# First attention: projections as fp16 pairs, another order of the side work, and value copies on ScalarE

### What is the reference?

```python
def _L0_attn_ref(node_features, ln_gamma, ln_beta, W_qkv, W_gate, b_gate, W_final, b_final):
    H, D = (8, 32)
    x = node_features                     # (16, 1024, 64)
    normed = (x - mu) / jnp.sqrt(var + EPS) * ln_gamma + ln_beta
    qkv = normed @ W_qkv.T
    q, k, v = jnp.split(qkv, 3, axis=-1)
    q, k, v = (to_heads(q), to_heads(k), to_heads(v))
    gate = jax.nn.sigmoid(to_heads(x @ W_gate.T + b_gate))
    scores = jnp.einsum('bhid,bhjd->bhij', q, k) * D ** (-0.5)
    attn = jax.nn.softmax(scores, axis=-1)
    out = jnp.einsum('bhij,bhid->bhjd', attn, v) * gate
    out = out.transpose(0, 2, 1, 3).reshape(B, N, H * D)
    return x + out @ W_final.T + b_final
...
h = _L0_tok_ref(x, ...)                   # embedding and convolution
h = h + _L0_attn_ref(_layernorm(h), ...)  # the stage of the change
h = h + _L0_ffn_ref(_layernorm(h), ...)
h = h + _L1_attn_ref(_layernorm(h), ...)
h = h + _L1_ffn_ref(_layernorm(h), ...)
```

### What does the change do?

The activations after the transpose (`xT`) and the weights of the query, key, value and gate projections are split into fp16 high and low parts. The two parts of the activations are stacked over 128 partitions, and two fp16 matmuls (with the high and the low part of the weights, on both halves) replace one fp32 matmul over 64 partitions. The weights are first scaled by 64, which later scales take out again. GpSimd gets the events `high_x` and `low_x`, SyncE four more copies a batch, and `q` waits for them. The copies out of the high parts start as soon as the high part is there. The value copies out of PSUM go from VectorE to ScalarE. LAG goes from 8 to 10, and the event tables are changed.

```diff
-LAG = 8
+LAG = 10
+WSA = 64.0
...
-READER = {"score": "act", "q": "act", "k": "act", "gate": "act", "xT": "dve", "v": "dve", "proj": "dve"}
-
-OWN = {8: ("q", 1), 12: ("k", 1), 15: ("high_q", 1), 17: ("low_q", 1), 18: ("high_k", 1), 20: ("low_k", 1),
-       27: ("v", 1), 29: ("gate", 1)}
-
-PREV = {14: ("proj", 0), 34: ("proj", 1)}
-
-NEXT = {22: ("stage", 0), 25: ("base", 0), 32: ("xT", 0), 40: ("q", 0), 43: ("high_q", 0), 44: ("low_q", 0),
-        48: ("k", 0), 50: ("high_k", 0), 51: ("low_k", 0), 56: ("v", 0), 58: ("gate", 0)}
+READER = {"score": "act", "q": "act", "k": "act", "gate": "act", "xT": "dve", "v": "act", "proj": "dve"}
+
+OWN = {10: ("q", 1), 13: ("k", 1), 14: ("high_q", 1), 15: ("low_q", 1), 18: ("high_k", 1), 19: ("low_k", 1),
+       24: ("v", 1), 28: ("gate", 1)}
+
+PREV = {16: ("proj", 0), 37: ("proj", 1)}
+
+NEXT = {22: ("stage", 0), 26: ("base", 0), 33: ("xT", 0), 34: ("high_x", 0), 35: ("low_x", 0), 42: ("q", 0),
+        45: ("k", 0), 46: ("high_q", 0), 47: ("low_q", 0), 50: ("high_k", 0), 51: ("low_k", 0), 52: ("v", 0),
+        57: ("gate", 0)}
...
+                    if e.kind in ("high_x", "low_x"):
+                        part, halves = (hi[0], (LOWER, UPPER)) if e.kind == "high_x" else (lo[0], (UPPER, LOWER))
+                        sp.dma_start(n_st[halves[0], :], part[LOWER, :]).then_inc(x_stacked.sem, 16)
+                        sp.dma_start(y_st[halves[1], :], part[UPPER, :]).then_inc(x_stacked.sem, 16)
+                        continue
...
+                        if e.kind == "q" and e.n == 0:
+                            pe.wait_ge(x_stacked.sem, x_stacked.take(4 * 16))
...
-                            last = nc.tensor.matmul(tile[:, j * HALF:(j + 1) * HALF], weight[rows, col:col + P],
-                                                    xT[rows, j * HALF:(j + 1) * HALF], start=True, stop=True)
+                            cols = slice(j * HALF, (j + 1) * HALF)
+                            for n in range(2):
+                                last = nc.tensor.matmul(tile[:, cols], weight[n][:, col:col + P], stack[:, cols],
+                                                        start=(n == 0), stop=(n == 1))
...
-                            last = nc.tensor.matmul(tile[:, t * P:(t + 1) * P], xT[D:P, t * P:(t + 1) * P],
-                                                    w_n[D:P, col:col + P], start=True, stop=True)
-                        last.then_inc(item_done["dve"].sem, 1)
+                            for n in range(2):
+                                last = nc.tensor.matmul(tile[:, t * P:(t + 1) * P], n_st[:, t * P:(t + 1) * P],
+                                                        wn_hl[n][:, col:col + P], start=(n == 0), stop=(n == 1))
+                        last.then_inc(item_done["act"].sem, 1)
...
+            for full in (w_n, w_y):
+                nc.vector.tensor_scalar(full[:, :], full[:, :], WSA, None, ALU.mult).then_inc(w_chain.sem, 1)
+            dve.wait_ge(w_chain.sem, w_chain.take(3))
+            for full, (high, low) in ((w_n, wn_hl), (w_y, wy_hl)):
+                nc.vector.tensor_copy(high[:, :], full[:, :]).then_inc(w_chain.sem, 1)
+                dve.wait_ge(w_chain.sem, w_chain.take())
+                nc.vector.tensor_tensor(low[:, :], full[:, :], high[:, :], ALU.subtract).then_inc(w_scaled.sem, 1)
...
-                        elif e.kind == "v":
-                            nc.vector.tensor_copy(v_sb[e.n][:, :, :].rearrange("p t d -> p (t d)"),
-                                                  tile[:, :]).then_inc(free.sem, 1)
+                            dve.drain().then_inc(xT_ready.sem, 1)
...
+                    elif e.kind == "v":
+                        nc.scalar.activation(v_sb[e.n][:, :, :].rearrange("p t d -> p (t d)"), tile[:, :],
+                                             ACT.Copy).then_inc(free.sem, 1)
...
+                    elif e.kind == "high_x":
+                        pool.wait_ge(xT_ready.sem, xT_ready.take())
+                        nc.gpsimd.tensor_tensor(hi[0][:, :], xT[:, :], one[:, :].to_broadcast([P, T]),
+                                                ALU.mult).then_inc(pool_done.sem, 1)
+                        pool.wait_ge(pool_done.sem, pool_done.take())
+                        pool.sem_inc(split_done.sem, 1)
+                    elif e.kind == "low_x":
+                        nc.gpsimd.tensor_tensor(lo[0][:, :], xT[:, :], hi[0][:, :],
+                                                ALU.subtract).then_inc(split_done.sem, 1)
```

More of the change, by code:

```diff
@@ L97, in attention0_weights @@
     w = Weights(ctx, nc, "a0")
-    w.w_n = w.tensor("w_qkv", [P, 3 * HEADS * DH], (lambda t: t[LOWER, :], wqkv))
-    w.w_y = w.tensor("w_gate", [P, HEADS * DH], (lambda t: t[UPPER, :], wgate))
+    w.w_n = w.tensor("w_qkv", [P, 3 * HEADS * DH], (lambda t: t[UPPER, :], wqkv),
+                     (lambda t: t[LOWER, :], wqkv))
+    w.w_y = w.tensor("w_gate", [P, HEADS * DH], (lambda t: t[UPPER, :], wgate),
+                     (lambda t: t[LOWER, :], wgate))
     w.w_f = w.tensor("w_fin", [P, GROUPS, D], (whole, wfin.rearrange("(g p) o -> p g o", p=P)))
@@ L500, in prep_events @@
 def prep_events():
-    return [Event("stage"), Event("base"), Event("xT"), Event("q"), Event("high_q"), Event("low_q"),
+    return [Event("stage"), Event("base"), Event("xT"), Event("high_x"), Event("low_x"), Event("q"), Event("high_q"), Event("low_q"),
             Event("k"), Event("high_k"), Event("low_k"), Event("v"), Event("gate")]
@@ L560, in emit_attention0 @@
         xT = sb("xT", [P, T])
+        wn_hl = [sb(f"wn_{n}", [P, 3 * HEADS * DH], F16) for n in ("hi", "lo")]
+        wy_hl = [sb(f"wy_{n}", [P, HEADS * DH], F16) for n in ("hi", "lo")]
+        n_st = sb("n_stack", [P, T], F16)
+        y_st = sb("y_stack", [P, T], F16)
         split_in = [sb(f"split_in{i}", [P, T]) for i in range(2)]
@@ L594, in emit_attention0 @@
         staged = s("staged")
+        xT_ready = s("xT_ready")
+        x_stacked = s("x_stacked")
+        w_chain = s("w_chain")
         copied = s("copied")
@@ L613, in body @@
                 for e in events:
-                    if e.kind not in ("low_q", "low_k"):
+                    if e.kind[:4] not in ("high", "low_"):
                         continue
-                    i = 0 if e.kind == "low_q" else 1
+                    sp.wait_ge(split_done.sem, split_done.take())
+                    if e.kind in ("high_x", "low_x"):
[3 more added lines that the diff above has]
+                        continue
+                    i = 0 if e.kind[-1] == "q" else 1
                     stack = (q_st, k_st)[i][e.n]
-                    parts = ((hi[0], lo[0], hi[0]), (hi[1], hi[1], lo[1]))[i]
-                    sp.wait_ge(split_done.sem, split_done.take())
-                    for n, part in enumerate(parts):
+                    part = (hi if e.kind[:4] == "high" else lo)[i]
+                    for n in {"high_q": (0, 2), "low_q": (1,), "high_k": (0, 1), "low_k": (2,)}[e.kind]:
                         for h in range(HG):
@@ L623, in body @@
                                          part[h * DH:(h + 1) * DH, :]).then_inc(stacked[e.n].sem, 16)
-                split_done.settle(sp)
+                for q in (split_done,):
+                    q.settle(sp)
             turns(sp, body)
@@ L631, in _ @@
             w.wait(pe)
-            pe.wait_ge(w_scaled.sem, w_scaled.take())
+            pe.wait_ge(w_scaled.sem, w_scaled.take(2))
             def body(b, b_next, events):
-                unread = 0
                 for e in events:
@@ L645, in body @@
                             pe.wait_ge(out_free.sem, out_free.take())
+                        if e.kind == "q" and e.n == 0:
+                            pe.wait_ge(x_stacked.sem, x_stacked.take(4 * 16))
                         free = slot_free[e.slot_reader]
-                        unread += (READER[e.kind] == "dve") - (e.slot_reader == "dve")
                         pe.wait_ge(free.sem, free.take())
-                        if e.kind == "q" and e.n == 0 and unread:
-                            xT_read = slot_free["dve"]
-                            pe.wait_ge(xT_read.sem, xT_read.taken + unread)
                     if e.kind == "score":
@@ L679, in body @@
                         col = e.n * P + (HEADS * DH if e.kind == "k" else 0)
-                        weight, rows = (w_y, UPPER) if e.kind == "gate" else (w_n, LOWER)
+                        weight, stack = (wy_hl, y_st) if e.kind == "gate" else (wn_hl, n_st)
                         for j in range(2):
-                            last = nc.tensor.matmul(tile[:, j * HALF:(j + 1) * HALF], weight[rows, col:col + P],
-                                                    xT[rows, j * HALF:(j + 1) * HALF], start=True, stop=True)
+                            cols = slice(j * HALF, (j + 1) * HALF)
+                            for n in range(2):
```

(18 more changed lines are left out.)

### What did one profiled run look like?

How to read it: one execution, slowest core, us unless ns; L and a number is a source line. 1 busy time by engine, 2 the same in 40 slices (tenths; PEclk the granted TensorE clock), 3 DMA queues, 4 the chain that set the end, 5 groups by cost and what they waited for, 6 DMA issues and landing times. The chain is left out here.

```text
span 3100.3 us, 49133 instructions
## 1 busy us (share of the span) xinstructions
PE 2795.9 (90%) x18838; PEld 1120.9 (36%) x18838; DVE 2134.2 (69%) x3010; ACT 1939.4 (63%) x2843; POOL 1099.3 (35%) x1030
## 2 busy tenths in 40 slices
PE   6885999999999999999999669999997999999475
PEld 4442233333333333333333234444443554454221
DVE  3443988888988888888888855455444455555567
ACT  2233888888888888888889635555553434333153
POOL 5541332232233232233222234444443222222376
PEclk9995999999999999999999879999997999999688
DMA  7650111110111111111111011211210000000011
GB/s 192 178 149 21 42 39 27 37 41 22 39 41 30 30 41 29 32 41 34 27 41 35 7 56 56 78 60 62 76 56 0 1 0 0 0 0 0 7 54 48
DMA packets 81718, 133.74 MB, mean 43 GB/s; under 512 B 27202, under 2 KB 29379, under 8 KB 81667
## 3 DMA queue, kind: packets, MB, share of 16 engines
q1 hardware_dynamic: 69890, 91.09, 10.8%
q0 software_dynamic: 11776, 41.97, 4.7%
HBM read 77.93 MB, written 4.72 MB: 27 GB/s over the span
## 5 line engine op out<-in xcount | busy, mean ns | idle before, releaser
L717 DVE TENSOR_REDUCE nmax<-ring 128x1 f32<-128x1024 f32 x1024 | 1189.3, 1211 | 122.6 <-PE ring L654 121.5
L767 ACT ACTIVATE exps<-ring,nmax 128x1024 f32<-128x1024 f32 x1024 | 1140.3, 1114 | 201.8 <-DVE nmax L717 200.4
L668 PE MATMUL outT<-exps,vz 128*32 128x256 f32 x8192 | 640.6, 391 | 1.6 <-POOL vz L798 1.1
L654 PE MATMUL ring<-k_stack,q_stack 96*128 96x512 f16 x2048 | 619.0, 387 | 21.1 <-DMA k_stack<-split_lo 13.7
L798 POOL TENSOR_TENSOR vz<-v,rz 128x128 f32<-128x128 f32 x257 | 102.5, 399 | 1038.5 <-DVE rz L724 953.6
L1038 ACT ACTIVATE hid<-hps,b 128x1024 f32<-128x1024 f32 x256 | 283.2, 1113 | 219.9 <-PE hps L981 219.8
L668 PEld LDWEIGHTS outT<-exps,vz 128*32 128x32 f32 x8192 | 168.9, 108 | 419.2 <-issue 337.6
L1424 DVE TENSOR_SCALAR a<-sps 128x1024 f32<-128x1024 f32 x128 | 156.1, 1220 | 212.0 <-PE sps L1325 210.4
L1458 ACT ACTIVATE a<-a 128x1024 f32<-128x1024 f32 x128 | 135.3, 1057 | 253.5 <-DVE a L1424 253.5
L654 PEld LDWEIGHTS ring<-k_stack,q_stack 96*128 96x128 f16 x2048 | 120.7, 98 | 457.6 <-ACT exps L767 313.5
L991 PE MATMUL yps<-hid,w 128*64 128x512 f32 x1024 | 268.7, 603 | 13.2 <-ACT hid L1038 13.2
(11 more groups left out here) (233 smaller groups left out, 3555.2 us busy)
## 6 DMA issues: line engine op xcount, KB each, us to landing
wb<-m_spread SPq DMA_DIRECT2D x256, 128.0 KB, 3.0
q_stack<-split_hi SPq DMA_DIRECT2D x256, 64.0 KB, 2.0
k_stack<-split_hi SPq DMA_DIRECT2D x256, 64.0 KB, 2.0
q_stack<-split_lo SPq DMA_DIRECT2D x128, 64.0 KB, 2.0
k_stack<-split_lo SPq DMA_DIRECT2D x128, 64.0 KB, 2.0
out_h<-h SPq DMA_DIRECT2D x16, 256.0 KB
win<-in_table,idx POOLq DMA_INDIRECT x128, 3.9
w1f<-in_m_w SPq DMA_DIRECT2D x2, 512.0 KB
```

The lines of the kernel that those rows point to most:

```text
L654: last = nc.tensor.matmul(tile[:, j * HALF:(j + 1) * HALF], q_st[e.group][:, e.head, e.tile * P:(e.tile + 1) * P], k_st[e.group][:, e.head ...
L668: last = nc.tensor.matmul(outT[h * DH:(h + 1) * DH, quarter], vz[:, e.n % EG, h * DH:(h + 1) * DH], e_sb[:, e.n % EG, h, quarter], start=f ...
L717: nc.vector.tensor_reduce(nmax[:, e.head:e.head + 1], ring[e.slot][:, :], axis=AX.X, op=ALU.max, negate=True).then_inc(max_done.sem, 1)
L767: nc.scalar.activation(e_sb[:, k, e.head, :], tile[:, :], ACT.Exp, bias=nmax[:, e.head:e.head + 1], scale=1.0, accum_out=zsum[:, k, e.head ...
```

### How fast was the old version?

| | |
|---|---|
| median of 3 runs | 3097.99 us (3097.36 to 3102.77) |
| profiled execution's own time | 3103.21 us |
| span of the profile | 3100.3 us |
| TensorE matmul busy | 2795.9 us (90%) |
| VectorE busy | 2134.2 us (69%) |
| ScalarE busy | 1939.4 us (63%) |
| GpSimd busy | 1099.3 us (35%) |

### What did the forecast say?

TensorE was taken to bound the first attention at 90.1 us a batch. A batch 5.4 us shorter over 15.5 batches gives 84 us, less about 8 us before the first batch: net 76 us, 3,020 us, range 2,985 to 3,060.

### Did it help?

Run time went down by 2.2%.

The changed kernel takes 3028.56 us (median of 4 runs, 3026.23 to 3034.80), against 3097.68 us before: a ratio of 0.9776, 95% interval 0.9765 to 0.9788, about 69 us faster. It lies inside the predicted range and 8.6 us above the predicted 3,020 us.

What follows compares the result with a forecast made beforehand.

Steps and rivals of the forecast that it cites:

- The main cause: First attention: TensorE, busy 98.6%, bounds the batch; six fp16 projections a batch save 5.6 us.
- The work of each engine: First attention, a batch: TensorE falls to some 83.5 us, VectorE falls to 78.3, ScalarE rises to 81.5.
- A query, key or gate projection: TensorE, first attention: four fp16 matmuls of the same 512 columns cost 1.04 us, against 1.98 us in fp32.
- A value projection: TensorE, first attention: 2.05 us before; an estimated 0.5 us saved on each of two, since 16 weight loads remain.
- The step that was mis-sized: First attention, three PSUM buffers: some gain goes to waits, so a batch takes 86 us, 5.4 less.
- the batch before: First attention: 420 maximum reductions in 600 us give 91.4 us a batch of 64 scores.
- The feared case: Every batch: split and stacked activations arrive late, TensorE waits some 6 us, gain gone, 3,105 us; chance of slower 0.06.
- The prologue: Before the first batch: activation splits, their copies and weight splitting are bare, costing about 8 us.

### Why was the prediction right, and where it was off?

**The main cause** was named rightly: TensorE bound the loop, and the fp16 projections shortened its work. With the projections alone put back to fp32 the kernel took 3120.67 us, against 3028.56 us for the changed kernel, and a batch 93.0 us against 87.49: all of the gain, and more, hangs on those matmuls. TensorE's work went from 90.7 us a batch to 83.7 with the change, and was 90.7 again with fp32 projections.

**The work of each engine** was sized well from the trace before. TensorE was put at 83.5 us a batch and measures 83.7 (95.7% of 87.49), VectorE at 78.3 and measures 78.8, ScalarE at 81.5 and measures 81.2. For TensorE two small errors cancel: its work before was put 0.6 us too low (90.1 for 90.7), and its saving 0.3 us too low (6.6 for 6.9). A query, key or gate projection was put at 1.04 us, and one takes 1.02. A value projection was put too high: it was to save 0.5 us of 2.05, because 16 weight loads stay. From its first matmul to the next score it now takes 1.19 us (1057.99 to 1059.18) instead of 1.98 (1151.75 to 1153.73), wait included.

**The step that was mis-sized** is the part of TensorE's saving that turns into waits. The prediction let the batch end at 86 us, 2.5 us above TensorE's 83.5, a step taken without a row for it, and got a saving of 5.4 us; the batch is 87.49 us and the saving 4.45. TensorE's idle time a batch is 3.75 us, up from 1.28, and of 6.9 us saved 2.5 went there. That the saving was missed by 0.95 us and not by 1.49, as the end of the batch was, is luck: the batch before was put at 91.4 us (600 us over 420 maxima), and the spacing of the transposes gives 91.94. A count over a window that is no whole number of batches is off by what it cuts.

**Where the rest of the saving went**: into waits for the three PSUM buffers and their readers. With a further 3.2 us of TensorE work a batch taken away (one fp16 matmul instead of two; TensorE busy 81.75 us of 88 at full clock) the best batches fell by only 0.8 us, to 86.7, and TensorE's waits for exponentials rose from 32.5 to 65.7 us in 1000. With 2.11 us of ScalarE work added that holds no buffer, a batch took 1.53 us more, though TensorE's work was as it was. So TensorE alone no longer sets the pace, and ScalarE, which got 2.0 us a batch of copies by this very change, takes part in it. With 2.41 us added on VectorE a batch took 0.44 us more, but 1.6 us of that work fell into waits that VectorE had at that place. Which of the two readers counts more is therefore not shown, nor what a fourth buffer would give.

**The value copies** on ScalarE are still worth having: with them back on VectorE the kernel took 3043.96 us and a batch 0.79 us more. ScalarE then had 2.0 us a batch less to do and waited 8.7 us a batch for maxima instead of 6.2, so the sum of its work alone does not set the pace either. A likely reason is the order: VectorE comes first at each buffer, and a copy in its line delays the next maximum. The longer waits fit that; no run separates it from the buffer that the copy holds.

**The order and the lag** brought nothing: with both as before the kernel took 3028.66 us, and a batch 0.16 us less than in the changed kernel. The feared case, TensorE waiting each batch for the stacked activations, did not come, even with the transpose and the first projection eight units apart: from 500 to 1500 us TensorE's waits list no such copy, in the changed kernel and with the old order.

**The prologue** was put 8 us longer; the first score started at 287.42 us instead of 284.45, 3.0 us later. The two splits and four copies did come bare, and the first projection started 7.1 us later (265.68 us instead of 258.57). But the projections of the first batch then took 6.1 us instead of 13.3, and the weight splits cost nothing: they overlap GpSimd's staging, and the first transposes start at 255.1 us in both kernels. The two errors pull apart: the batch gives about 15 us less than forecast (0.95 x 15.5), the prologue 5 us more. The time landed 8.6 us above the forecast, 2 us of it from rounding 3,022 (3097.99 less 76) to 3,020.

What stays open: with fp32 projections the rest of the change costs 1.1 us a batch. TensorE's work is then the same 90.7 us as before, and its idle time 2.3 us instead of 1.3; 0.65 us of that is one wait for an exponential, about 4 us after the transpose copy. With the old order and lag, and fp16 projections, that wait is absent. So it comes with the order or the lag; which of the two, and what makes the rest, is not shown.

### What carries over to other kernels?

When one engine is 98.6% busy and the next are 87 to 88%, cutting its work pays only down to the next limit: here 6.9 us less TensorE work gave 4.45 us, and 3.2 us more cut gave 0.8. To learn what the limit is after such a change, add a known piece of work to one engine at a time and see how much of it reaches the end: 73% on ScalarE and 18% on VectorE, where the busy shares are 93% and 90%. Look in the trace at the place where it is added: most of the VectorE work had fallen into waits, so the two shares are of these places and not of the engines. Take the period of a loop from one event to its next instance, not from counts in a window.

### What did the hardware show that was not expected?

With less work TensorE became slower for short stretches. In the kernel with one fp16 matmul in place of two, the granted clock fell in seven of the 14 periods between transposes (0.79 of full speed in the mean of one 8 us window, 0.50, that is 1.2 GHz, in the 2 us from 1130 us, and 2.4 GHz around it). Six of these batches took 88.1 to 88.3 us instead of 86.7; the seventh is the first, which is shorter by itself and took 86.39 us, where the changed kernel took 85.59. This took away the whole gain: the mean is 87.37 us, against 87.35 in the changed kernel, whose clock stood at 1.00 from 330 to 1600 us. It is no matter of one execution: the mean granted clock was 0.947 to 0.950 in the four runs of this kernel, and 0.952 to 0.956 in the four of the changed kernel. Before one of the falls TensorE had waited 0.57, 0.45 and 0.53 us for exponentials between short matmuls (1126.47 to 1128.64 us), and the 16 products behind it took 1.94 us. Another batch of the same run has the same three waits (at 1039.77, 1040.81 and 1041.94 us) and no fall: its 16 products take 1.07 us.

```profile
1039.77 0.59 PE L697 MATMUL ring<-n_stack,wn_hi 128*128 128x512 f16 x2 [0.57 <-ACT exps L788]
1040.81 0.60 PE L668 MATMUL ring<-k_stack,q_stack 96*128 96x512 f16 x2 [0.45 <-ACT exps L788]
1041.94 0.61 PE L668 MATMUL ring<-k_stack,q_stack 96*128 96x512 f16 x2 [0.53 <-ACT exps L788]
1042.48 1.07 PE L682 MATMUL outT<-exps,vz 128*32 128x256 f32 x16
```

So these waits alone do not decide it. What does decide it stays open.
